# A gated attention and mixture-of-experts block: context held for all batches, a ring of eight experts instead of four, the expert loop written out

## The chip, the cores and the metric

The kernel runs on one core of one Trainium2 chip. The metric is the time of one execution in device microseconds, from three runs of which the median is given. The profile is of one execution of its own, and its span (first to last instruction) is a little shorter than that execution's time. Of the engines, PE is the matrix engine (PEld its weight loads), DVE the vector engine, ACT the scalar engine, POOL the GpSimd engine, and SP the queue that issues most of the transfers. All transfers, whoever issues them, run on the core's 16 DMA engines.

## The reference

Two residual steps on `x` of 8 batches x 128 rows x 256 columns, in float32:

```python
x = x + tanh(g_xattn) * xattn(layernorm(x), ctx, ctx)       # 8 batches, 128 channels as 8 heads of 16
x = x + tanh(g_ffn)   * ffn(layernorm(x), wg_router, w_gate, w_up, w_down, ws_gate, ws_up, ws_down)
```

`xattn` normalises each head's 16 channels of query and key, takes `softmax(5 * q k)` over 256 key columns, and sums the values with it. `ffn` takes the 1024 rows as tokens:

```python
scores = softmax(x2d @ wg_router.T)                 # 32 experts
topk_w, topk_idx = top_k(scores, 6)                 # each token goes to 6 experts
C = 2 * (T * 6 // 32)                               # 384 places per expert, in token order
g, u = xe @ w_gate[e], xe @ w_up[e]                 # 256 -> 176
ye = (silu(g) * u) @ w_down[e]                      # 176 -> 256
y = sum over the 6 experts of topk_w * ye  +  (silu(x2d @ ws_gate) * (x2d @ ws_up)) @ ws_down
```

## The kernel before

There are two stages with an overlap in the middle.

**Attention and routing** (up to about 101 us). A loop over steps `t` is written out on every engine with batches staggered: in step `t` PE makes the scores of batch `t`, weighs the values of `t - 1`, and turns, routes and places the tokens of `t - 2` (lines 446 to 484); ACT takes the exponentials; DVE normalises queries and keys of the batches ahead and finds each token's six experts and places (lines 998 to 1033). In DVE's step `t`, `ln1(t + 3)` (line 1021) stands ahead of `normalise(t + 2)` and of the routing of batch `t - 2`, and waits for POOL's `rstd(t + 3)`. POOL's own order (lines 1190 to 1196) is: `rstd(t + 3)`, one split of a shared weight for `t < 4`, and from `t = 3` on `scatter(t - 3)`, six indirect transfers that write the batch's rows of `zrow` to their places in `slot_rows` in HBM. So `scatter(0)` stands ahead of `rstd(7)`. `scatter(0)` first waits for all of the clearing (`s_init`), because places that no token takes must hold zeros and a token number out of range.

SP's order (lines 249 to 281) is: `x` of all batches and `ctx` of batches 0 to 3 (buffer `qc` has `QC = 4` places, whose first half holds the normalised query), constants, router and shared weights; three of the six clearing transfers (2560 KB each, from one SBUF row broadcast to `slot_rows`); then for batches 4 to 7 a wait for a free place in `qc`, the `ctx` load and, for all but the last, another clearing transfer; then two transfers that clear the accumulators; then, when all keys are turned and normalised, the weights of experts 0 to 3. When all scatters have landed it issues the slot rows of experts 0 to 3.

**Shared expert** (PE from about 102 to 138 us), beside which POOL finishes the scatters.

**The 32 experts** (138 to 297 us). Each expert takes two tiles of 128 slot rows. For expert `e` PE first turns the slot rows of `e + 1` (line 494, `turn_slots`), then makes gate and up of tile 0, turns and multiplies the hidden rows of `e - 1`, makes gate and up of tile 1, and so on (lines 561 to 572). Each product is three passes over high and low parts (line 408), so ACT makes the high part of every weight and row tile (lines 724, 750, 756, 761) and DVE the low part (lines 1043, 1049, 1076, 1082). DVE also multiplies the hidden values (line 1088) and scales the outputs (line 1097), and POOL adds them to one of two accumulators in HBM with an indirect transfer (line 1206), two per expert.

The weights (`wgu`, `wd`) and the slot rows (`slot`) lie in rings of `RING = 4` experts. SP (lines 291 to 300) loads the weights of expert `e + 4` when both parts of `e`'s down weight are made, and the slot rows of `e + 4` when both output tiles of `e` are scaled (`s_toka`, `s_ys[1]`). Those tiles are finished late in the work of `e + 1`, and the slot rows of `e + 4` are turned at the start of `e + 3`.

`experts` (line 235) writes out 5 experts, then loops 6 times over 4 experts with register arithmetic for semaphore counts and addresses, then writes out 3. At the end the two accumulators are read, added to `x2` and stored.

Of the kernel before, what the change touches and what calls it, by code (L numbers as in the profile page):

```python
# [13 lines left out]
P = 128  # L14
# [3 lines left out]
KC = 2  # L18
# [19 lines left out]
QC = 4  # L38
QK = 3
RING = 4  # L40
# [7 lines left out]
def flamingo_block_kernel(nc, x, ctx_kv, g_xattn, g_ffn, wg_router, w_gate, w_up, w_down,  # L48
# [4 lines left out]
    with ExitStack() as ctx:  # L53
# [6 lines left out]

        cst = sb("cst", [P, C_END])
# [23 lines left out]
        vm = sb("vm", [P, 3, 2, KC, P])  # L85
# [27 lines left out]

        wgu = sb("wgu", [P, RING, KC, 2 * F])
        tok_a = sb("tok_a", [P, RING, TILES], U32)

        def carve(flat, at, *shape):

            n = 1
            for d in shape:
                n *= d
            dims = dict(zip("abcd", shape))
            order = " ".join(dims)
            return flat[:, at:at + n].rearrange(f"p ({order}) -> p {order}", **dims), at + n

        probs_flat = probs[:, :, :, :, :].rearrange("p a b c d -> p (a b c d)")
        per = B // FIN_CHUNKS
        fin, _ = carve(probs_flat, 2 * RING * TILES * T, FIN_CHUNKS, TILES, per * T)  # L130
        ysc, at = carve(probs_flat, 0, RING, TILES, T)
# [6 lines left out]
        wd, _ = carve(qc[:, :, :, :].rearrange("p a b c -> p (a b c)"), 0, RING, 2, T)  # L138
        wd = wd[0:FH]
# [93 lines left out]
        PEEL = RING + 1  # L233

        def experts(eng, body):

            for e in range(PEEL):
                body(e, e % RING)
            groups = (E - PEEL) // RING
            with eng.Fori(0, groups) as i:  # L240
                for j in range(RING):
                    body(i * RING + (PEEL + j), (PEEL + j) % RING)
            for e in range(PEEL + groups * RING, E):
                body(e, e % RING)


        @block.sync
        def _(sp):
# [78 lines left out]
        def _(pe):  # L327
# [8 lines left out]
            def turn_v(b):  # L336
# [8 lines left out]
                for c in range(KC):  # L345
                    last = pe.transpose(t_ps[:, c, :], qc[:, b % QC, 1, c * P:(c + 1) * P], ident)
# [139 lines left out]
            def turn_slots(e, r, par):  # L486

                pe.wait_ge(s_x_in[r], e // RING * 16 + 16 if isinstance(e, int) else (e - r) * (16 // RING) + 16)
                if not (isinstance(e, int) and e < 2):
                    pe.wait_ge(s_xl, e - 1)  # L490
# [29 lines left out]
            def gate_up(e, r, par, t):  # L520
# [4 lines left out]
                if not (isinstance(e, int) and e == 0):  # L525
                    pe.wait_ge(s_h[t], e)
# [7 lines left out]
            def turn_hidden(e, t):  # L534
                pe.wait_ge(s_h[t], e + 1)
                if not (isinstance(e, int) and e == 0):
                    pe.wait_ge(s_hTl[t], e)
# [4 lines left out]
            def down(e, r, t):  # L542
# [4 lines left out]
                if not (isinstance(e, int) and e == 0):  # L547
                    pe.wait_ge(s_ys[t], e)
# [12 lines left out]
            def expert(e, r):  # L561
                first, final = isinstance(e, int) and e == 0, isinstance(e, int) and e == E - 1
# [11 lines left out]
            experts(pe, expert)  # L574
# [31 lines left out]
        def _(act):  # L606
# [19 lines left out]
            def squares(b):  # L626
                act.wait_ge(s_q, b + 1)
                if b >= 2:
                    act.wait_ge(s_ss, b - 1)
                act.activation(sq[:, b % 2, :], qc[:, b % QC, :, :].rearrange("p a n -> p (a n)"), ACT.Square).then_inc(s_sq, 1)  # L630
# [89 lines left out]
            def gate_up_high(e, r, par):  # L720
                act.wait_ge(s_w_in[r], e // RING * 48 + 48 if isinstance(e, int) else (e - r) * (48 // RING) + 48)
                if not (isinstance(e, int) and e < 2):
# [17 lines left out]
            def silu(e, t):  # L740
                act.wait_ge(s_gu[t], e + 1)
                if not (isinstance(e, int) and e == 0):
# [3 lines left out]
            def hidden_high(e, t):  # L746
                act.wait_ge(s_hps[t], e + 1)
                if not (isinstance(e, int) and e == 0):
# [3 lines left out]
            def slots_high(e, par):  # L752
                act.wait_ge(s_xps, e + 1)
                if not (isinstance(e, int) and e < 2):
# [3 lines left out]
            def down_high(e, r):  # L758
                if not (isinstance(e, int) and e == 0):
# [5 lines left out]
            def expert(e, r):  # L765
                first, final = isinstance(e, int) and e == 0, isinstance(e, int) and e == E - 1
# [11 lines left out]
            experts(act, expert)  # L778
# [13 lines left out]
        def _(dve):  # L792
# [14 lines left out]
            def ln1(b):  # L807
# [3 lines left out]
                if b >= QC:  # L811
                    dve.wait_ge(s_qkn, b - QC + 1)
                dve.tensor_scalar(qc[:, b % QC, 0, :], xs[:, b, :], mv1[:, b, 0:1], rstd1[:, b:b + 1],
                                  ALU.subtract, ALU.mult).then_inc(s_q, 1)

            def normalise(b):
# [4 lines left out]
                if b >= QK:  # L821
                    dve.wait_ge(s_sc, 2 * (b - QK + 1))
                dve.scalar_tensor_tensor(out=qkn[:, b % QK, 0, :], in0=rn[:, b % 2, T:2 * T], scalar=1 / NORM_EPS / UNSHIFT,
                                         in1=qc[:, b % QC, 1, :], op0=ALU.min, op1=ALU.mult)

                for a in range(2):
                    last = dve.scalar_tensor_tensor(out=qkn[:, b % QK, 1 + a, :], in0=rn[:, b % 2, 0:T], scalar=norm_cap[a],
                                                    in1=qc[:, b % QC, 0, :], op0=ALU.min, op1=ALU.mult)
# [210 lines left out]
            def gate_up_low(e, r, par):  # L1039
                dve.wait_ge(s_gh, e + 1)  # L1040
                if not (isinstance(e, int) and e < 2):
# [3 lines left out]
            def slots_low(e, par):  # L1045
                dve.wait_ge(s_xh, e + 1)
                if not (isinstance(e, int) and e < 2):
# [24 lines left out]
            def down_low(e, r):  # L1072
                dve.wait_ge(s_dh, e + 1)
                if not (isinstance(e, int) and e == 0):
# [3 lines left out]
            def hidden_low(e, t):  # L1078
                dve.wait_ge(s_hTh[t], e + 1)
                if not (isinstance(e, int) and e == 0):  # L1080
# [3 lines left out]
            def hidden(e, t):  # L1084
                dve.wait_ge(s_sg[t], e + 1)
                if not (isinstance(e, int) and e == 0):
# [6 lines left out]
            def scale_y(e, r, t):  # L1093
# [3 lines left out]
                dve.tensor_scalar(ysc[:, r, t, :], bank[6 + t][:, 0:T], slot_weight(e, r, t), None, ALU.mult).then_inc(s_ys[t], 1)  # L1097

            def scale_first_y(e, r):
# [4 lines left out]
                dve.tensor_copy(tok_a[:, r, :], slot[:, r, :, R_TOK].bitcast(U32)).then_inc(s_toka, 1)  # L1104


            def expert(e, r):
                first, final = isinstance(e, int) and e == 0, isinstance(e, int) and e == E - 1
# [15 lines left out]
            experts(dve, expert)  # L1124
# [23 lines left out]
        def _(pool):  # L1148
# [49 lines left out]
            def add_rows(e, r, t):  # L1198

                pool.wait_ge(s_ys[t], e + 1)  # L1200
                if t == 0:
                    pool.wait_ge(s_toka, e + 1)
                    if not (isinstance(e, int) and e < 2):
                        pool.wait_ge(s_acc[r % 2], e // 2 * 32 if isinstance(e, int) else (e - r) * 16 + r // 2 * 32)
                pool.sem_inc(s_added[t], 1)
                pool.indirect_dma_start(  # L1206
                    out=acc_dram[r % 2][:, :], out_offset=bass.IndirectOffsetOnAxis(ap=tok_a[:, r, t:t + 1], axis=0),
                    in_=ysc[:, r, t, :], in_offset=None, compute_op=ALU.add).then_inc(s_acc[r % 2], 16)
# [5 lines left out]
            def expert(e, r):  # L1214
                if not (isinstance(e, int) and e == 0):
# [68 lines left out]
```

## Time and profile before

| | |
|---|---|
| median of three runs (lowest to highest) | 322.07 us (314.16 to 324.41) |
| the profiled execution: time, span | 318.5 us, 316.7 us |
| instructions | 7078 |
| busy: PE, PEld, DVE, ACT, POOL | 79%, 64%, 67%, 54%, 52% |
| moved by DMA | 69.09 MB, 218 GB/s over the span |
| mean granted clock of PE | 0.93 of full |
| last of the chain of waits, largest share | DMA `xs<-slot_rows`, 16% |

Busy shares are over the whole span and mix the stages. The page's chain is the work that ended last, followed back step by step to what released it. A DMA share is the time that packets took over the time of 16 engines; overlapping packets can take it over 1.

### The profile page before, as it was taken

What the parts mean: (1) busy time and instruction counts of PE and PEld (TensorE: products, weight loads), DVE (VectorE), ACT (ScalarE), POOL (GpSimd) and SP (SyncE); (2) the same over time, 40 slices, a digit from 0 to 9 for tenths busy, and PEclk for the clock granted to TensorE, in tenths of its full rate; (3) what the DMA queues carried; (4) which work ended last, traced back from release to release, by engine and by line L of the source; (5) the groups of instructions that cost most, each with busy time, mean ns of one, the idle gap of its engine ahead of it and who ended that gap; (6) DMA issues with size and microseconds to landing.
All of it is one profiled execution on the core that took longest, in us unless ns stands there. A gap on an engine that the chain in (4) does not pass through costs nothing.

```text
span 316.7 us, 7078 instructions
## 1 busy us (share of the span) xinstructions
PE 249.3 (79%) x2084; PEld 203.2 (64%) x2084; DVE 213.1 (67%) x600; ACT 170.3 (54%) x367; POOL 163.9 (52%) x146
## 2 busy tenths in 40 slices
PE   0568879949989789989799899899998888979300
PEld 0233445524555679979789798798898887869200
DVE  2350386644566765569789888889988878887306
ACT  4374576845665464446466566566666655654100
POOL 3240342487667766004657566576576656566800
PEclk9985989987999989999999999999999999999755
DMA  7999999943594323504999999999999999894676
GB/s 204 314 395 374 367 364 360 360 167 127 158 299 165 135 104 126 168 2 108 248 210 229 262 208 240 245 197 260 229 216 265 223 221 219 210 217 47 70 214 203
DMA packets 65351, 69.09 MB, mean 218 GB/s; under 512 B 4656, under 2 KB 63664, under 8 KB 65328
## 3 DMA queue, kind: packets, MB, share of 16 engines
q1 hardware_dynamic: 53520, 52.54, 54.6%
q0 software_dynamic: 11520, 16.26, 24.6%
q8 instruction: 12, 0.20, 0.3%
q14 instruction: 11, 0.09, 0.1%
q10 hardware_dynamic: 288, 0.00, 0.0%
HBM read 33.40 MB, written 35.39 MB: 217 GB/s over the span
## 4 chain that ended last, share of the span: by engine, by line
PE 38%; DMA 24%; DVE 13%; issue 10%; ACT 10%; POOL 2%; DVEq 1%; POOLq 1%; SPq 0%; ACTq 0%
DMA xs<-slot_rows 16%; PE score_ps L408 12%; PE bank L408 6%; DMA qc<-in_ctx_dram 5%; PE bank L376 5%; PE score_ps L358 5%; PE score_ps L494 4%; ACT parts_a L724 3%; ACT probs L636 3%; DVE probs L1097 2%; PE bank L334 2%; DMA acc<-probs,tok_a 2%; DVE parts_b L1082 2%; POOL slot_rows L1179 1%; PE bank L539 1%
## 5 line engine op out<-in xcount | busy, mean ns | idle before, releaser
L1206 POOL DMA_INDIRECT acc<-probs,tok_a x64 | 99.3, 1551 | 76.8 <-DVE tok_a L1104 64.7
L408 PE MATMUL score_ps<-parts_a 128*128 128x352 f32 x256 | 74.1, 333 | 0.4 <-issue 0.4
L408 PE MATMUL bank<-parts_a,parts_b 88*128 88x256 f32 x384 | 61.0, 295 | 1.1 <-DVE parts_b L1082 1.0
L1179 POOL DMA_INDIRECT slot_rows<-zrow,dest x48 | 47.8, 996 | 22.1 <-issue 12.7
L408 PEld LDWEIGHTS bank<-parts_a,parts_b 88*128 88x128 f32 x384 | 49.5, 190 | 1.6 <-issue 1.5
L408 PEld LDWEIGHTS score_ps<-parts_a 128*128 128x128 f32 x256 | 46.4, 188 | 0.7 <-issue 0.6
L408 PE MATMUL score_ps<-parts_a,parts_b 128*128 128x352 f32 x128 | 41.0, 321 | 0.0
L744 ACT ACTIVATE probs<-score_ps 128x176 f32<-128x176 f32 x64 | 20.3, 317 | 32.3 <-PE score_ps L408 32.3
L756 ACT CAST parts_a<-score_ps 128x512 fp32r<-128x512 f32 x32 | 18.8, 587 | 33.4 <-PE score_ps L494 33.4
L636 ACT ACTIVATE probs<-score_ps 128x2048 f32<-128x2048 f32 x16 | 30.0, 1875 | 12.3 <-PE score_ps L358 11.8
L494 PE MATMUL score_ps<-cst,xs 128*128 128x128 f32 x128 | 20.7, 284 | 16.2 <-DMA xs<-slot_rows 15.5
L1043 DVE TENSOR_TENSOR parts_a<-wgu,parts_a 128x704 fp32r<-128x704 f32 x32 | 28.6, 892 | 7.3 <-ACT parts_a L724 7.2
L1049 DVE TENSOR_TENSOR parts_b<-score_ps,parts_a 128x512 fp32r<-128x512 f32 x32 | 22.0, 688 | 15.1 <-ACT parts_a L756 14.7
L1097 DVE TENSOR_SCALAR probs<-bank,xs 128x256 f32<-128x256 f32 x64 | 30.4, 475 | 1.0 <-issue 0.6
L494 PEld LDWEIGHTS score_ps<-cst,xs 128*128 128x128 f32 x128 | 13.6, 141 | 21.5 <-DMA xs<-slot_rows 16.5
L1082 DVE TENSOR_TENSOR parts_b<-bank,parts_b 88x256 fp32r<-88x256 f32 x64 | 26.6, 416 | 0.1
L724 ACT CAST parts_a<-wgu 128x704 fp32r<-128x704 f32 x32 | 25.0, 780 | 0.0
L539 PE MATMUL bank<-cst,probs 128*88 128x128 f32 x128 | 24.4, 271 | 0.0
L408 PEld LDWEIGHTS score_ps<-parts_a,parts_b 128*128 128x128 f32 x128 | 24.3, 190 | 0.0
L358 PE MATMUL score_ps<-qkn 32*128 32x256 f32 x256 | 22.1, 467 | 2.7 <-ACT probs L636 2.7
L750 ACT CAST parts_b<-bank 88x256 fp32r<-88x256 f32 x64 | 23.6, 368 | 0.1
L334 PE MATMUL bank<-sq,cst 128*128 128x512 f32 x16 | 12.4, 865 | 13.5 <-ACT sq L630 13.5
(114 smaller groups left out, 395.9 us busy)
## 6 DMA issues: line engine op xcount, KB each, us to landing
slot_rows<-empty SPq DMA_DIRECT2D x6, 2560.0 KB, 14.5
xs<-slot_rows SPq DMA_DIRECT2D x32, 320.0 KB, 3.5
wgu<-in_L_ffn_w_gate_dram SPq DMA_DIRECT2D x32, 176.0 KB
wgu<-in_L_ffn_w_up_dram SPq DMA_DIRECT2D x32, 176.0 KB
qc<-in_L_ffn_w_down_dram SPq DMA_DIRECT2D x32, 176.0 KB
acc<-zero_row SPq DMA_DIRECT2D x2, 1152.0 KB, 10.6
probs<-acc SPq DMA_DIRECT2D x8, 256.0 KB, 4.0
xs<-in_x_dram SPq DMA_DIRECT2D x8, 128.0 KB, 3.4
```

Of the source, the lines that this page charges most:

```text
L358: last = pe.matmul(pair_ps[:, i, c * T:(c + 1) * T], qkn[q, b % QK, 0, c * P:(c + 1) * P], qkn[q, b % QK, 1 + a, :], start=True, stop=True)
L408: mm = pe.matmul(ps, x_part, w_part, start=first and i == 0, stop=last and i == 2)
L494: last = pe.transpose(bank[par][:, k * P:(k + 1) * P], slot[:, r, t, c * P:(c + 1) * P], ident)
L539: last = pe.transpose(bank[4 + t][0:FH, c * P:(c + 1) * P], h[:, t, c * FH:(c + 1) * FH], ident)
L636: act.activation(probs[:, b % 2, a, :, :], pair_ps, ACT.Exp, scale=ALPHA * UNSHIFT * UNSHIFT).then_inc(s_p, 1)
L724: act.copy(wgu_r[:, par, 0, :, :], wgu[:, r, :, :]).then_inc(s_gh, 1)
L750: act.copy(hT_r[:, t, 0, :], bank[4 + t][0:FH, 0:2 * P]).then_inc(s_hTh[t], 1)
L1043: dve.tensor_tensor(wgu_r[:, par, 1, :, :], wgu[:, r, :, :], wgu_r[:, par, 0, :, :].bitcast(F32), ALU.subtract).then_inc(s_gl, 1)
L1082: dve.tensor_tensor(hT_r[:, t, 1, :], bank[4 + t][0:FH, 0:2 * P], hT_r[:, t, 0, :].bitcast(F32), ALU.subtract).then_inc(s_hTl[t], 1)
L1097: dve.tensor_scalar(ysc[:, r, t, :], bank[6 + t][:, 0:T], slot_weight(e, r, t), None, ALU.mult).then_inc(s_ys[t], 1)
L1179: pool.indirect_dma_start(out=slot_dram[:, :], out_offset=bass.IndirectOffsetOnAxis(ap=dest[:, b, k:k + 1], axis=0), in_=zrow[:, b, :], in ...
L1206: pool.indirect_dma_start(out=acc_dram[r % 2][:, :], out_offset=bass.IndirectOffsetOnAxis(ap=tok_a[:, r, t:t + 1], axis=0), in_=ysc[:, r, ...
```

## The change

1. `QC` is gone: `qc` has a place for each of the 8 batches, and all `ctx` loads are issued with the `x` loads, ahead of the clearing, with no wait. The six clearing transfers are issued in one run.
2. `RING` is 8: weights, slot rows and their semaphores. The ring of weights takes the memory of the attention's buffers (`qc`, `sq`, `rn`, `qkn`, `vm`), now carved from one tensor `arena`. The slot ring stays over `xs`. The scaled outputs and token numbers keep four places (`YR = 4`).
3. Since the weights lie over `vm` too, SP waits for the last weighted values (`s_pv`) before it loads the first weights.
4. The expert loop is written out for all 32 experts on all engines and on SP; waits and addresses become constants.

```diff
-QC = 4
-RING = 4
+RING = 8
+YR = 4
...
-        qc = sb("qc", [P, QC, 2, T])
-        sq = sb("sq", [P, 2, 2 * T])
-        rn = sb("rn", [P, 2, 2 * T])
-        qkn = sb("qkn", [P, QK, 3, T])
+        arena = sb("arena", [P, max(B * 2 * T + 4 * 2 * T + QK * 3 * T + 6 * KC * P, RING * (KC * 2 * F + 2 * T))])
+        qc, at = carve(arena[:, :], 0, B, 2, T)
+        sq, at = carve(arena[:, :], at, 2, 2 * T)
+        rn, at = carve(arena[:, :], at, 2, 2 * T)
+        qkn, at = carve(arena[:, :], at, QK, 3, T)
+        vm, _ = carve(arena[:, :], at, 3, 2, KC, P)
...
+        wgu, at = carve(arena[:, :], 0, RING, KC, 2 * F)
+        wd = carve(arena[:, :], at, RING, 2, T)[0][0:FH]
+        tok_a = sb("tok_a", [P, YR, TILES], U32)
...
                 sp.dma_start(xs[:, b, :], x[b]).then_inc(s_in[b], 16)
-                if b < QC:
-                    sp.dma_start(qc[:, b, 1, :], ctx_kv[b]).then_inc(s_in[b], 16)
+                sp.dma_start(qc[:, b, 1, :], ctx_kv[b]).then_inc(s_in[b], 16)
...
             sp.wait_ge(s_row0, 2)
-            for i in range(FILLS - 3):
+            for i in range(FILLS):
                 clear_slots(i)
-            for b in range(QC, B):
-                sp.wait_ge(s_vT, b - QC + 1)
-                sp.wait_ge(s_qkn, b - QC + 1)
-                sp.dma_start(qc[:, b % QC, 1, :], ctx_kv[b]).then_inc(s_in[b], 16)
-                if b < B - 1:
-                    clear_slots(FILLS - 3 + b - QC)
...
             sp.wait_ge(s_qkn, B)
+            sp.wait_ge(s_pv, B)
             for e in range(RING):
                 load_weights(sp, e, e, s_w_in[e])
...
-            with sp.Fori(0, E // RING - 1) as i:
-                for r in range(RING):
-
-                    sp.wait_ge(s_dh, i * RING + (r + 1))
-                    sp.wait_ge(s_dl, i * RING + (r + 1))
-                    load_weights(sp, i * RING + (r + RING), r, s_w_in[r])
-
-                    sp.wait_ge(s_toka, i * RING + (r + 1))
-                    sp.wait_ge(s_ys[1], i * RING + (r + 1))
-                    load_slots(sp, i * RING + (r + RING), r, TILES, 0, s_x_in[r])
+            for e in range(RING, E):
+
+                sp.wait_ge(s_dh, e - RING + 1)
+                sp.wait_ge(s_dl, e - RING + 1)
+                load_weights(sp, e, e % RING, s_w_in[e % RING])
+
+                sp.wait_ge(s_toka, e - RING + 1)
+                sp.wait_ge(s_ys[1], e - RING + 1)
+                load_slots(sp, e, e % RING, TILES, 0, s_x_in[e % RING])
...
-            experts(pe, expert)
+            for e in range(E):
+                expert(e, e % RING)
...
                 dve.wait_ge(s_rstd1, b + 1)
-                if b >= QC:
-                    dve.wait_ge(s_qkn, b - QC + 1)
-                dve.tensor_scalar(qc[:, b % QC, 0, :], xs[:, b, :], mv1[:, b, 0:1], rstd1[:, b:b + 1],
+                dve.tensor_scalar(qc[:, b, 0, :], xs[:, b, :], mv1[:, b, 0:1], rstd1[:, b:b + 1],
...
-                dve.tensor_scalar(ysc[:, r, t, :], bank[6 + t][:, 0:T], slot_weight(e, r, t), None, ALU.mult).then_inc(s_ys[t], 1)
+                dve.tensor_scalar(ysc[:, e % YR, t, :], bank[6 + t][:, 0:T], slot_weight(e, r, t), None, ALU.mult).then_inc(s_ys[t], 1)
```

The same replacement of `experts(...)` is made on ACT, DVE and POOL.

## Rows read from the trace of the kernel before

**Rows 1.** Stretches: start:end and length, busy of each engine, PE clock, DMA share, GB/s.

```profile
16.00:24.00 8.00, 4.98 (x38) 2.91 (x30) 4.11 (x10) 5.88 (x10) 3.19 (x4) 0.81 1.06 394
64.00:72.00 8.00, 3.31 (x46) 2.13 (x42) 4.02 (x18) 2.94 (x6) 6.15 (x9) 0.80 0.38 138
151.13:285.03 133.90, 119.18 (x864) 112.24 (x864) 115.70 (x272) 79.91 (x189) 84.08 (x55) 1.00 0.98 229
```

**Rows 2.** The chain of waits in the expert stage: start us, us, what.

```profile
151.13 0.66 PE score_ps L494 x4
...
196.79 3.39 DMA xs<-slot_rows
...
238.96 0.65 PE score_ps L494 x4
...
243.42 0.66 PE score_ps L494 x4
...
285.03 0.66 PE score_ps L494 x4
```

**Rows 3.** What PE waited for from 143 to 296 us: total us, times, longest.

```profile
PE score_ps L494 <- DMA xs<-slot_rows: 15.5, 23, 1.9
PE bank L408 <- DVE parts_b L1082: 1.0, 1, 1.0
```

**Rows 4.** What DVE waited for in the same stretch.

```profile
DVE parts_a L1043 <- ACT parts_a L724: 6.8, 29, 0.3
```

**Rows 5.** DMA queues from 145 to 285 us: packets, MB, share of 16 engines.

```profile
q1 hardware_dynamic: 27772, 24.11, 62.1%
q0 software_dynamic: 8057, 7.34, 33.7%
q8 instruction: 2, 0.03, 0.1%
q14 instruction: 4, 0.03, 0.1%
```

**Rows 6.** SP's issues in order of time: start us, us to issue, what, how many.

```profile
2.59 0.43 SPq L255 DMA_DIRECT2D qc<-in_ctx_dram  x1
...
43.67 1.24 SPq L265 DMA_DIRECT2D slot_rows<-empty  x1
...
83.85 0.37 SPq L223 DMA_DIRECT2D wgu<-in_L_ffn_w_gate_dram  x1
...
126.78 1.91 SPq L231 DMA_DIRECT2D xs<-slot_rows  x4
143.03 0.39 SPq L223 DMA_DIRECT2D wgu<-in_L_ffn_w_gate_dram  x1
```

**Rows 7.** The clearing issued between 43 and 45 us: KB, us to landing.

```profile
slot_rows<-empty SPq DMA_DIRECT2D x1, 2560.0 KB, 14.1
```

**Rows 8.** POOL in order of time: start us, us, what, idle before it.

```profile
58.92 1.41 POOL L1179 DMA_INDIRECT slot_rows<-zrow,dest  x1 [4.59 <-DVE dest L949]
...
124.20 0.97 POOL L1179 DMA_INDIRECT slot_rows<-zrow,dest  x1 [0.30 <-issue]
```

**Rows 9.** DVE in order of time.

```profile
51.84 0.28 DVE L926 TENSOR_SCALAR zrow<-kept,wrec,tg 128x32 f32<-128x32 f32 x1
...
67.71 0.41 DVE L813 TENSOR_SCALAR qc<-xs,mv,rstd 128x256 f32<-128x256 f32 x1 [5.02 <-POOL rstd L1158]
```

**Rows 10.** The chain of waits in the attention.

```profile
29.74 12.71 DMA qc<-in_ctx_dram
```

**Rows 11.** All DMA from 10 to 58 us.

```profile
DMA packets 14238, 17.68 MB, mean 368 GB/s; under 512 B 237, under 2 KB 14234, under 8 KB 14234
```

**Rows 12.** PE's weighing of values from 86 to 104 us: duration, first and last start.

```profile
L376 PE MATMUL bank<-probs,cst x96: 378/379/404, 87.3 to 100.6; 128*32 128x256 f32 x96
```

**Rows 13.** ACT and PE where the expert stage begins.

```profile
133.11 0.80 ACT L724 CAST parts_a<-wgu 128x704 fp32r<-128x704 f32 x1
135.57 0.60 PE L494 MATMUL score_ps<-cst,xs 128*128 128x128 f32 x4
```

More of the change, by code:

```diff
@@ L486, in turn_slots @@
             def turn_slots(e, r, par):
-                pe.wait_ge(s_x_in[r], e // RING * 16 + 16 if isinstance(e, int) else (e - r) * (16 // RING) + 16)
-                if not (isinstance(e, int) and e < 2):
+                pe.wait_ge(s_x_in[r], e // RING * 16 + 16)
+                if e >= 2:
                     pe.wait_ge(s_xl, e - 1)
@@ L524, in gate_up @@
                     pe.wait_ge(s_xl, e + 1)
-                if not (isinstance(e, int) and e == 0):
+                if e >= 1:
                     pe.wait_ge(s_h[t], e)
@@ L535, in turn_hidden @@
                 pe.wait_ge(s_h[t], e + 1)
-                if not (isinstance(e, int) and e == 0):
+                if e >= 1:
                     pe.wait_ge(s_hTl[t], e)
@@ L546, in down @@
                 pe.wait_ge(s_hTl[t], e + 1)
-                if not (isinstance(e, int) and e == 0):
+                if e >= 1:
                     pe.wait_ge(s_ys[t], e)
@@ L561, in expert @@
             def expert(e, r):
-                first, final = isinstance(e, int) and e == 0, isinstance(e, int) and e == E - 1
+                first, final = e == 0, e == E - 1
                 if not final:
@@ L720, in gate_up_high @@
             def gate_up_high(e, r, par):
-                act.wait_ge(s_w_in[r], e // RING * 48 + 48 if isinstance(e, int) else (e - r) * (48 // RING) + 48)
-                if not (isinstance(e, int) and e < 2):
+                act.wait_ge(s_w_in[r], e // RING * 48 + 48)
+                if e >= 2:
                     act.wait_ge(s_gu[TILES - 1], e - 1)
@@ L741, in silu @@
                 act.wait_ge(s_gu[t], e + 1)
-                if not (isinstance(e, int) and e == 0):
+                if e >= 1:
                     act.wait_ge(s_h[t], e)
@@ L747, in hidden_high @@
                 act.wait_ge(s_hps[t], e + 1)
-                if not (isinstance(e, int) and e == 0):
+                if e >= 1:
                     act.wait_ge(s_y[t], e)
@@ L753, in slots_high @@
                 act.wait_ge(s_xps, e + 1)
-                if not (isinstance(e, int) and e < 2):
+                if e >= 2:
                     act.wait_ge(s_gu[TILES - 1], e - 1)
@@ L758, in down_high @@
             def down_high(e, r):
-                if not (isinstance(e, int) and e == 0):
+                if e >= 1:
                     act.wait_ge(s_y[0], e)
@@ L765, in expert @@
             def expert(e, r):
-                first, final = isinstance(e, int) and e == 0, isinstance(e, int) and e == E - 1
+                first, final = e == 0, e == E - 1
                 if not final:
@@ L776, in expert @@
                 hidden_high(e, 0)
-            experts(act, expert)
+            for e in range(E):
+                expert(e, e % RING)
             hidden_high(E - 1, 1)
@@ L1040, in gate_up_low @@
                 dve.wait_ge(s_gh, e + 1)
-                if not (isinstance(e, int) and e < 2):
+                if e >= 2:
                     dve.wait_ge(s_gu[TILES - 1], e - 1)
@@ L1046, in slots_low @@
                 dve.wait_ge(s_xh, e + 1)
-                if not (isinstance(e, int) and e < 2):
+                if e >= 2:
                     dve.wait_ge(s_gu[TILES - 1], e - 1)
@@ L1073, in down_low @@
                 dve.wait_ge(s_dh, e + 1)
-                if not (isinstance(e, int) and e == 0):
+                if e >= 1:
                     dve.wait_ge(s_y[0], e)
@@ L1079, in hidden_low @@
                 dve.wait_ge(s_hTh[t], e + 1)
-                if not (isinstance(e, int) and e == 0):
+                if e >= 1:
                     dve.wait_ge(s_y[t], e)
@@ L1085, in hidden @@
                 dve.wait_ge(s_sg[t], e + 1)
-                if not (isinstance(e, int) and e == 0):
+                if e >= 1:
                     dve.wait_ge(s_hps[t], e)
@@ L1122, in expert @@
                     scale_y(e - 1, (r - 1) % RING, 1)
-            experts(dve, expert)
+            for e in range(E):
+                expert(e, e % RING)
             hidden_low(E - 1, 1)
@@ L1214, in expert @@
             def expert(e, r):
-                if not (isinstance(e, int) and e == 0):
+                if e >= 1:
                     for t in range(TILES):
                         add_rows(e - 1, (r - 1) % RING, t)
-            experts(pool, expert)
+            for e in range(E):
+                expert(e, e % RING)
             for t in range(TILES):
```

53 lines of the change are left out of this document (19 added, 34 removed).

## The prediction, made before the change was timed

> **What bounds the kernel now.** I read the stretches first, since the busy shares of the page mix stages. From 16 to 24 us the DMA engines are full (share 1.06, 394 GB/s) while PE has work for 5 of 8 us; from 64 to 72 us PE has 3.3 us of work and the DMA little; in the expert stage PE is busy 119.2 of 133.9 us, DVE 115.7, and the DMA share is 0.98 [rows 1]. So three things stand near their limit in the experts, and the chain must say which is last. It shows PE's turning of slot rows beginning, again and again, the moment a load of slot rows lands; one such load is shown, 3.39 us [rows 2]. PE's list of waits agrees: 15.5 us in 23 waits for slot rows, and 1.0 us for anything else [rows 3].
>
> The mechanism is in the ring. The slot rows of `e + 4` may be issued only when both outputs of `e` are scaled, late in `e + 1`, and are turned at the start of `e + 3`: between them lies one expert's work, which must hold a landing of 3.4 us or more. From turning expert 4's rows at 151.13 to turning expert 31's at 285.03 are 27 experts in 133.90 us, 4.96 us each [rows 2]. Where the load was there in time, one turn follows another after 243.42 - 238.96 = 4.46 us [rows 2]; the chain has two more such pairs, of 4.45 and 4.43.
>
> In the attention the chain names a `ctx` load, 12.71 us [rows 10], queued behind the clearing. That is the tempting reading. I think it is wrong to count it as a gain, and say why below.
>
> **Part 1, the experts' ring.** With eight places the rows of `e + 8` are issued late in `e + 1` and turned in `e + 7`: five experts, over 20 us, for the same landing. PE's wait of 15.5 us goes. What is late next is PE or DVE itself. PE's busy time is 119.18 / 27 = 4.41 us an expert [rows 1]; DVE's is 115.70 / 27 = 4.29, and it waits for ACT's high weights 6.8 us in 29 times, 0.23 each [rows 4], which no ring removes: 4.52. The unstalled pairs say 4.46. I take 4.48: 27 x (4.96 - 4.48) = 13.0 us, and 0.8 us for the wait ahead of expert 4 itself, 13.8 together. Ends: all of the 15.5 us of waits, or, at 4.60 an expert, 9.7 + 0.8 = 10.5 us.
>
> Does the DMA allow it? In 140 us, q1 (loads) took 62.1% and q0 (the adds) 33.7% [rows 5]. With about 28 sets of loads in that stretch that is 0.621 x 140 / 28 = 3.1 us a set, plus 0.337 x 140 / 28.5 = 1.66 us of adds: 4.8 us an expert by these packet times, over PE's 4.48. So steady running would be bound by the DMA. But it isn't steady: eight sets are in before the first release at 143.03 [rows 6], so 24 remain. At 4.8 us each the last lands near 143 + 24 x 4.8 = 258 us, where PE at 4.48 wants it at 151 - 0.8 + 27 x 4.48 = 271. The DMA would have to take over 5.3 us a set to matter. The price of the DMA's limit is therefore 0, covered by the four sets loaded early.
>
> **Part 2, those four sets.** The added wait for `s_pv` puts the first weights after PE's last weighing, at 100.6 + 0.4 = 101 us [rows 12], where they began at 83.85 [rows 6]. Behind that wait on SP stand all the weights and the slot rows. Weights are 24 issues of under 0.5 us each and at most 8 x 3.1 = 25 us of DMA (that counts the slot rows too), so they are in by 126; ACT wants the first at 133.11 [rows 13]. The slot rows still go out when the scatters have landed, at 126.78, and expert 0's lead the queue; PE turns them at 135.57 [rows 13], against about 131 for a landing. Cost 0, with 4.5 us of cover. Scatters may share the engines with more loads; POOL issues them one every 1.39 us (47 steps from 58.92 to 124.20 [rows 8]), and the 4.5 us cover a slip of them too. Ends: 0 and, if the landings slip by 7 us, 2.5.
>
> **Part 3, context ahead.** Follow POOL. The weights that batch 0's scatter needs are ready at 51.84 [rows 9], but the scatter starts at 58.92 [rows 8]. The row names a DVE result as the releaser, but what fits is the last clearing transfer: issued 43.67 [rows 6], landed 14.1 us later [rows 7], 57.8. Behind the six scatter issues stands `rstd(7)`; DVE's `ln1(7)` waits 5.02 us for it, to 67.71 [rows 9], and everything of later steps waits behind `ln1(7)` on DVE. With context early, the engines reach that same point some 15 us sooner and wait there longer. The attention is held by the clearing, not by `ctx`. The clearing is held by bytes: the engines are full from 10 to 58 us, and the same bytes must move before its end. So the gain is what the queue's efficiency gives: the run averages 368 GB/s [rows 11], and reached 394 with clearing alone [rows 1]. 17.68 MB at 394 would take 44.9 instead of 48 us, 3.1 less. Against it: four more loads ahead of the first clearing, 0.43 us of SP each [rows 6], 1.7 us if the DMA runs dry meanwhile. I take 1.0 us of gain, between -3.1 and +1.7. PE's restart at about 70 us already comes with the clock partly at its lower level of 1.2 GHz (0.80 granted in that stretch, of 2.4 [rows 1]); it had idled just before. A longer idle repeats that, cost 0.
>
> **Part 4, the loop written out.** Nothing in the trace shows a cost of the loop: apart from slot rows PE waited 1.0 us in all of it [rows 3]. 0, with ends in the rivals.
>
> In the expert stretch, with six jumps back, the two instruction queues, q8 and q14, fetched 2 and 4 blocks [rows 5]; a jump back fetched nothing that can be seen. The Trainium skill (Runtime: NRT & Kernel Launch, Instruction fetch mechanics) says that a taken branch out of the two fetched pages stalls the engine, and prefers full unrolling; by it there would be a gain beyond the sum.
>
> **Sum.** -13.8 - 1.0 = -14.8 us. The profiled execution took 318.5, so 303.7. The three runs' median is 322.07, 3.6 above it; the same saving gives 307.3. I predict 307.
>
> **Rivals.**
> - *The next dependency binds at once.* DVE's slots and weights come from ACT, and the waits for slot rows may have hidden a loop among PE, ACT and DVE of 4.75 us. Against it: three unstalled pairs at 4.43 to 4.46. But each followed a stall, in which DVE could catch up, and no two unstalled ones follow each other. Saving 27 x 0.21 + 1.8 = 7.5: 314.6.
> - *The adds suffer.* Loads queued deeper make the adds land later; POOL waits for the add of two experts ago, DVE for POOL, PE for DVE. For: both queues together are near 1. Against: two experts' time, 9 us, covers one add. At 0.3 us an expert, 32 x 0.3 = 9.6: saving 5.2, 316.9.
> - *The ring doesn't relieve.* If some other event gates the slot loads, PE's wait stays and only the 1.0 us and the first four experts' waits (at most 2 x 1.9) go: 317 to 321.
> - *The front gives more.* If the 12.71 us of `ctx` were truly on the path, say half of it, 6.4 us more: 301. Or the jumps back did cost; nearest price is one fetched block: 2 blocks in 0.1% of 16 engines x 140 us are about 1.1 us each, six of them 6.6 us: 301 as well. Against both stand the clearing's landing and the missing waits.
> - *Slower: instruction fetches.* The trace holds 6 blocks for the 11 experts written or held as code in that stretch [rows 5]; 31 experts make about 17, 11 more. Each passes through full DMA engines. If each stopped its engine on the path for as long as a slot load takes, 3.4 us, that is 37 us: 322 - 14.8 + 37 = 344. It turns the change slower from 14.8 / 11 = 1.35 us on the path each. Against it: the six that are there leave PE with 1.0 us of other waits in all.
>
> **How the numbers follow.** Forecast 0.60; next dependency 0.13; adds 0.07; no relief 0.06; more gain 0.09; fetches 0.05. The range: from 300, which holds the front at its better end (302 to 303 by the median) and the profiled execution's basis, to 316, which takes in the rival of the next dependency and the worse ends of parts 1 to 3 (322.07 - 10.5 + 1.7 + 2.5 = 315.8). Within 2% of before is 315.6 to 328.5, about what can be told from no change. Faster: 0.60 + 0.09 + half of 0.13 and a little of the adds, 0.77. Same: 0.18. Slower: 0.05.
>
> **What would show it.** After: PE's waits for slot rows nearly gone, with turns 4.4 to 4.6 us apart over two and more experts in a row; weights issued from 101 us in one run; q1's loads ended 15 to 20 us before the last expert; the first scatter between 56 and 61 us, DVE waiting for `rstd(7)` for nearly 20 us instead of 5; `ctx` gone from the chain, with clearing or POOL in its place. It is wrong if turns stay over 4.7 apart, if the first scatter moves by more than 3 us, or if a wait of PE's code appears between experts.

## The result and the profile after

The changed kernel took 301.64 us in the median of four runs (300.42 to 302.94), against 320.34 for the kernel before; the ratio is 0.9535, 95% interval 0.9398 to 0.9671. Forecast was 307, in a range of 300 to 316. Its profiled execution took 302.94 us with a span of 300.8, against 318.5 and 316.7: 15.6 us less. That is near the forecast's 14.8, but partly by luck: the ring gave 6.8 us more than its term, and a longer tail of adds at the end, for which the sum had nothing, took 5.7 us back. By the medians the saving is 18.7 us. The forecast of 307 also held 3.6 us by which the median before lay above the profiled execution (322.07 against 318.5); after the change the median lies 1.3 us below the profiled execution. That spread between executions, and no mechanism, is 4.9 of the 5.7 us between the 307.3 of the sum and 301.64.

The terms are easiest to see from the stretches, as in [rows 1] (start:end and length, busy of PE, PEld, DVE, ACT, POOL, PE clock, DMA share, GB/s), of the kernel after:

```profile
10.00:58.00 48.00, 40.25 (x427) 21.16 (x427) 24.40 (x86) 34.68 (x58) 11.80 (x18) 0.89 1.03 360
...
60.00:70.00 10.00, 0.48 (x12) 0.00 (x0) 0.89 (x3) 0.45 (x1) 7.65 (x9) 0.74 0.75 257
...
70.00:80.00 10.00, 8.19 (x84) 4.56 (x88) 6.41 (x28) 5.85 (x13) 7.56 (x9) 0.75 0.33 120
...
150.00:205.00 55.00, 55.00 (x417) 54.00 (x417) 53.29 (x131) 38.30 (x91) 38.76 (x25) 1.00 1.07 263
```

In the expert stage PE has no gap left: 55 of 55 us. The DMA engines, which in [rows 1] moved 229 GB/s at a share of 0.98, now move 263 at 1.07. So 0.98 was not their limit. In the attention PE stands nearly still from 60 to 70 us.

Two more stretches, of the front, before and after:

```profile
10.00:14.00 4.00, 0.75 (x2) 0.50 (x2) 2.06 (x6) 2.00 (x5) 0.62 (x2) 1.00 1.01 320
14.00:50.00 36.00, 28.33 (x264) 14.60 (x262) 15.03 (x39) 21.59 (x33) 9.77 (x13) 0.81 1.05 374
```

```profile
10.00:14.00 4.00, 0.86 (x1) 0.50 (x2) 2.06 (x6) 1.76 (x5) 0.79 (x2) 1.00 0.85 235
14.00:50.00 36.00, 31.39 (x322) 16.39 (x320) 17.26 (x55) 25.84 (x41) 11.01 (x16) 0.86 1.05 373
```

With all context loads ahead, SP issues the first clearing transfer at 11.67 instead of 9.77 us, and from 10 to 14 us the DMA engines move less, 235 against 320 GB/s. From 14 to 50 us the rate is the same.

The chain of waits in the expert stage (start us, us, what) answers to [rows 2]:

```profile
145.32 0.44 PE score_ps L473 x4
...
149.56 0.44 PE score_ps L473 x4
...
153.79 0.44 PE score_ps L473 x4
...
158.02 0.44 PE score_ps L473 x4
```

Turn follows turn after 4.23 or 4.24 us, where before it was 4.96 on average. A load of slot rows isn't in the chain any more, and no wait for one in PE's list ([rows 3] had 15.5 us). SP and the ends of the other engines, in order of time:

```profile
101.59 0.37 SPq L223 DMA_DIRECT2D arena<-in_L_ffn_w_gate_dram  x1
...
126.96 4.37 SPq L231 DMA_DIRECT2D xs<-slot_rows  x8
...
244.20 0.37 SPq L231 DMA_DIRECT2D xs<-slot_rows  x1
...
284.09 7.94 SPq L293 DMA_DIRECT2D probs<-acc  x8
```

```profile
275.17 0.48 DVE L1076 TENSOR_SCALAR probs<-bank,xs 128x256 f32<-128x256 f32 x1
```

```profile
60.50 1.23 POOL L1159 DMA_INDIRECT slot_rows<-zrow,dest  x1 [11.52 <-issue]
...
123.42 0.97 POOL L1159 DMA_INDIRECT slot_rows<-zrow,dest  x1 [0.30 <-issue]
...
282.17 1.55 POOL L1186 DMA_INDIRECT acc<-probs,tok_a  x1 [0.30 <-issue]
284.02 1.54 POOL L1186 DMA_INDIRECT acc<-probs,tok_a  x1 [0.30 <-issue]
```

The last output is scaled by 275.65 us (275.17 + 0.48), and the last add is issued only at 284.02, 8.4 us later. Before, the two rows read:

```profile
296.55 0.48 DVE L1097 TENSOR_SCALAR probs<-bank,xs 128x256 f32<-128x256 f32 x1
```

```profile
299.69 1.54 POOL L1206 DMA_INDIRECT acc<-probs,tok_a  x1 [0.31 <-issue]
```

that is 2.7 us. The account is then: start of the experts 0.8 us earlier (expert 1's rows turned at 137.62, before at 138.43); from there to the last scaled output 20.6 us less; the adds' backlog 5.7 more; the end, from the last add on, 0.2 less. Together 15.9 us of span. The first of these terms is not clear of the spread: in the five other profiles with the same front and eight or six places, below, those rows are turned at 137.65 to 139.89 us.

### The profile page after: what moved, and what is told of

Its sections match the earlier page's. It is cut to its first block, busy times and chain, and to the rows that moved or that the text cites. A ratio compares the mean times of both kernels' runs of the same rounds, so it can differ in the third digit from the quotient of the medians.

```text
span 300.8 us, 6620 instructions
## 1 busy us (share of the span) xinstructions
PE 240.0 (80%) x2084; PEld 200.5 (67%) x2084; DVE 206.8 (69%) x600; ACT 169.9 (56%) x367; POOL 168.3 (56%) x146
## 4 chain that ended last, share of the span: by engine, by line
PE 39%; DMA 16%; SPq 12%; POOL 11%; issue 10%; DVE 6%; ACT 4%; POOLq 1%; DVEq 0%; ACTq 0%
PE score_ps L387 16%; PE bank L387 11%; SPq L250 9%; POOL acc L1186 9%; DMA acc<-probs,tok_a 9%; DMA slot_rows<-empty 7%; PE score_ps L473 3%; PE score_ps L337 3%; PE bank L518 2%; PE bank L355 2%; ACT probs L616 2%; POOL slot_rows L1159 2%; SPq L240 1%; SPq L239 1%; PE bank L395 1%
## 5 line engine op out<-in xcount | busy, mean ns | idle before, releaser
L1186 POOL DMA_INDIRECT acc<-probs,tok_a x64 | 104.4, 1632 | 56.7 <-DVE tok_a L1083 25.0
L1022 DVE TENSOR_TENSOR parts_a<-arena,parts_a 128x704 fp32r<-128x704 f32 x32 | 28.5, 891 | 4.5 <-ACT parts_a L704 0.8
L704 ACT CAST parts_a<-arena 128x704 fp32r<-128x704 f32 x32 | 25.0, 780 | 0.0
L337 PE MATMUL score_ps<-arena 32*128 32x256 f32 x256 | 22.0, 466 | 2.7 <-ACT probs L616 2.7
L1055 DVE TENSOR_TENSOR parts_a<-arena,parts_a 88x512 fp32r<-88x512 f32 x32 | 21.6, 676 | 0.2 <-ACT parts_a L741 0.2
L313 PE MATMUL bank<-arena,cst 128*128 128x512 f32 x16 | 11.8, 827 | 12.3 <-ACT arena L610 12.3
L1067 DVE TENSOR_TENSOR probs<-score_ps,probs 128x176 f32<-128x176 f32 x64 | 21.1, 330 | 0.7 <-ACT probs L724 0.7
## 6 DMA issues: line engine op xcount, KB each, us to landing
acc<-zero_row SPq DMA_DIRECT2D x2, 1152.0 KB, 14.8
```

The source lines that it names most:

```text
L337: last = pe.matmul(pair_ps[:, i, c * T:(c + 1) * T], qkn[q, b % QK, 0, c * P:(c + 1) * P], qkn[q, b % QK, 1 + a, :], start=True, stop=True)
L704: act.copy(wgu_r[:, par, 0, :, :], wgu[:, r, :, :]).then_inc(s_gh, 1)
L1022: dve.tensor_tensor(wgu_r[:, par, 1, :, :], wgu[:, r, :, :], wgu_r[:, par, 0, :, :].bitcast(F32), ALU.subtract).then_inc(s_gl, 1)
L1186: pool.indirect_dma_start(out=acc_dram[r % 2][:, :], out_offset=bass.IndirectOffsetOnAxis(ap=tok_a[:, e % YR, t:t + 1], axis=0), in_=ysc[: ...
```

## The experiments

Nine kernels ran in twelve runs, in three jobs on three chips. Each job has its own runs of the kernel before, so across jobs ratios compare better than times.

**Ring back to four.**

```diff
-RING = 8
+RING = 4
```

> The changed kernel with the ring set back to 4 places, context ahead and loop written out as changed. My theory (all of the gain in the expert stage is the ring's): turns of slot rows about 4.9 us apart again, PE's waits for slot rows near 15 us, time within 2 us of the kernel before (318 to 322). Rival (context ahead or the written-out loop gives a good part): under 314.

Measured: 319.86 us, ratio 1.0119 (1.0049 to 1.019). PE's waits:

```profile
PE score_ps L473 <- DMA xs<-slot_rows: 16.3, 20, 2.4
```

So the whole gain is the ring's. The other parts together gave nothing, and by this interval cost some 2 to 6 us (0.5% to 1.9%). That is as expected for PE's waits; the time is 2.2 us above the kernel before of its job. The chain of this kernel also shows a pair of turns without a stall between, 4.43 us apart:

```profile
158.68 0.66 PE score_ps L473 x4
...
163.11 0.44 PE score_ps L473 x4
```

The timeline has the same two turns:

```profile
158.68 0.66 PE L473 MATMUL score_ps<-cst,xs 128*128 128x128 f32 x4 [2.35 <-DMA xs<-slot_rows]
...
162.94 0.60 PE L473 MATMUL score_ps<-cst,xs 128*128 128x128 f32 x4
```

They start 4.26 us apart. PE's products overlap: in a full pipeline a turn starts 0.16 or 0.17 us before the product ahead of it ends. The chain counts the second turn only from that end, 163.11, and so makes its start later and its length 0.44. The first turn waited, overlaps with nothing and has its true start in both views. A pair that begins with a stall thus looks 0.17 us longer in the chain than it is.

**Context late again.**

```diff
-                sp.dma_start(qc[:, b, 1, :], ctx_kv[b]).then_inc(s_in[b], 16)
+                if b < 4:
+                    sp.dma_start(qc[:, b, 1, :], ctx_kv[b]).then_inc(s_in[b], 16)
...
-            for i in range(FILLS):
+            for i in range(FILLS - 3):
                 clear_slots(i)
+            for b in range(4, B):
+                sp.wait_ge(s_vT, b - 3)
+                sp.wait_ge(s_qkn, b - 3)
+                sp.dma_start(qc[:, b, 1, :], ctx_kv[b]).then_inc(s_in[b], 16)
+                if b < B - 1:
+                    clear_slots(FILLS - 7 + b)
```

> The changed kernel with SP's old order: context of batches 4 to 7 between the clearing transfers, each behind its two waits, in buffers that are free anyway. My theory (the attention is held by the clearing through the first scatter and rstd of batch 7, so context ahead gives nothing): 300 to 303 us, first scatter between 58 and 61 us. Rival (the 12.7 us that the chain put on a context load were on the path, at least half): 307 or more.

Measured: 297.53 us, ratio 0.9424 (0.9343 to 0.9504), below the range that I gave. Removing the context part of the change does no harm; if anything it helps. Its stretch from 70 to 80 us, to be held against the one of the changed kernel:

```profile
70.00:80.00 10.00, 9.44 (x126) 5.47 (x126) 6.66 (x33) 7.02 (x14) 7.56 (x9) 1.00 0.35 125
```

PE's clock is at its higher level throughout, 2.4 GHz, where the changed kernel has 0.75 over the same stretch, a mixture with 1.2 GHz. DVE's wait for `rstd(7)`, with the kernel changed and with context late:

```profile
69.11 0.41 DVE L792 TENSOR_SCALAR arena<-xs,mv,rstd 128x256 f32<-128x256 f32 x1 [11.67 <-POOL rstd L1138]
```

```profile
67.86 0.41 DVE L799 TENSOR_SCALAR arena<-xs,mv,rstd 128x256 f32<-128x256 f32 x1 [2.58 <-POOL rstd L1145]
```

Both go on at nearly the same time, 1.25 us apart. The context loads decide only how long the engines stand still before it.

**The register loop kept.** The experts run as before in `experts(...)`, with a ring of eight (9 written out, 2 passes of 8, 7 written out):

```diff
-            for e in range(E):
-                expert(e, e % RING)
+            experts(pe, expert)
```

> Ring of 8 and context ahead, but the experts in a register loop as before (9 written out, 2 passes of 8, 7 written out). My theory (the loop costs nothing that ends on the path): within 1 us of the changed kernel, 301 to 303, turns 4.23 us apart. Rival (jumps back and register waits cost): turns 4.3 or more apart inside the loop, 304 to 308.

Measured: 301.96 us, ratio 0.9549 (0.9481 to 0.9617). In the stretch that holds both passes:

```profile
160.00:260.00 100.00, 100.00 (x758) 98.21 (x757) 97.06 (x239) 69.88 (x167) 79.18 (x48) 1.00 1.04 249
```

PE has no gap, so writing out the loop gives no time (a loop of four experts a pass with a ring of eight was not run). The Trainium skill (Runtime: NRT & Kernel Launch, Instruction fetch mechanics) prefers full unrolling, since a taken branch out of the fetched pages stalls. Here a loop of two passes on each engine cost nothing that the stretch or the time shows.

**rstd of batch 7 ahead of the first scatter.**

```diff
-                if t + 3 < B:
+                if t + 3 < B and t != 4:
                     rstd(t + 3, *ln1)
                 if t < 4:
                     split_shared(t)
+                if t == 3:
+                    rstd(7, *ln1)
```

> The changed kernel with one step of POOL moved: rstd of batch 7 ahead of the first scatter instead of behind it. My theory (with context early, the attention stands still only because that step is queued behind the scatter that waits for the clearing): DVE's wait of 11.7 us for it goes, the attention ends about 11 us earlier (near 92 us), the scatters end where they did (near 124 us), since POOL issues them back to back from 60.5 us, and they with the slot rows' landing set the start of the experts: at 130 to 132 us instead of 137.6. Time 295 to 297. Rival (POOL's scatters or PE hold the attention anyway): 300 to 302.

Measured: 294.34 us, the median of four from 290.71 to 300.53, too spread for an interval. Expert 1's rows were turned at 130.28 us, as expected; the last scatter was issued at 120.94, earlier than the expected 124. It was run again with more rounds:

> Context ahead and rstd of batch 7 ahead of the first scatter, once more in five rounds, since two of its four times lay above the others. My theory: most runs 290 to 293 us, those above it with a later tail of adds. Rival (295 or more is its usual time, so that it is no better than with context late): median 295 to 297.

Measured: 292.8 us (290.49 to 294.89), ratio 0.9148 (0.9089 to 0.9207). The median is where it was expected, but three of the six times lie above 293. It beats both kernels. DVE's wait is gone, and the chain shows what is last before the experts now:

```profile
121.75 2.88 DMA slot_rows<-zrow,dest
...
124.69 3.01 DMA xs<-slot_rows
...
127.83 1.08 PE score_ps L473 x4
```

The scatters' landing and the first slot load end the wait, as expected; PE waits 5.0 us for them there (3.7 in the profile of the run before). The price of POOL's order is 7 to 8 us: 292.8 against the 300.03 that the changed kernel takes in the same job (below). The changed kernel leaves that on the table.

**The changed kernel again, and both orders at once.**

> The changed kernel itself once more, so that the next three stand beside it on the same chip. Expected: 300 to 303 us; start of the experts near 138 us, 138 us from there to the last scaled output whatever the tail; the tail from there to the last add between 3 and 9 us, if it depends on how adds and loads meet rather than on the code.

Measured: 302.94 us, ratio 0.9492 (0.9417 to 0.9566). Start of the experts (expert 1's turn) 139.69; last scaled output 277.25 + 0.48, last add 282.40: 4.7 us, where the first profile had 8.4.

> Both orders at once: context of batches 4 to 7 between the clearing transfers, and POOL's rstd of batch 7 ahead of the first scatter. With context ahead and rstd first the fast runs were near 291 us. My theory (once rstd is out of the scatter's shadow, the context loads are what the attention waits for, so context ahead pays only then): the attention ends 3 to 6 us later than with context ahead, experts from 132 to 134 us, time 293 to 296. Rival (late context is never worse, since the scatters bound both): 290 to 292.

Measured: 295.72 us, ratio 0.9235 (0.9173 to 0.9298). Experts from 133.85, where with context ahead they began at 130.28 and 131.57 in the two profiles. So context ahead seems to pay once `rstd(7)` stands first: 0.9148 against 0.9235, though from two jobs and with intervals that overlap. With context late POOL gets to the first scatter only at 64.58 us, behind `rstd(7)`, which DVE's statistics of the last batch must precede:

```profile
63.23 0.22 POOL L1143 TENSOR_SCALAR ve<-mv 128x1 f32<-128x1 f32 x1 [6.33 <-DVE mv L789]
...
64.58 1.22 POOL L1166 DMA_INDIRECT slot_rows<-zrow,dest  x1 [0.47 <-issue]
```

**No reloading of weights.** Left out: the weight loads of experts 8 to 31, which compute with those of experts 0 to 7.

```diff
             for e in range(RING, E):
-
-                sp.wait_ge(s_dh, e - RING + 1)
-                sp.wait_ge(s_dl, e - RING + 1)
-                load_weights(sp, e, e % RING, s_w_in[e % RING])
...
-                act.wait_ge(s_w_in[r], e // RING * 48 + 48)
+                act.wait_ge(s_w_in[r], 48)
```

> The changed kernel that leaves out the weight loads of experts 8 to 31: they compute with the weights of experts 0 to 7, so the output is not the reference's. That takes away nearly two thirds of the bytes that q1 moves in the loop. My theory (the last adds come late because they share full DMA engines with the loads; PE itself isn't slowed): turns stay 4.23 us apart, POOL's waits for landed adds go, the last add is issued within 3 us of the last scaled output instead of 8.4, time 294 to 297. Rival (POOL is late by its own issue time of 1.55 to 2.08 us an add): tail stays at 6 to 9 us, time 300 to 302.

Measured: 299.06 us, ratio 0.9368 (0.9312 to 0.9424), 3.9 us below the changed kernel of its job but outside both ranges that I gave. Last scaled output 276.29 + 0.48, last add 279.59: 2.8 us, as expected. PE isn't faster (138 us from start to last scaled output, as with all loads). The adds' packets (queue q0) took 47.2% of the engines' time from 150 to 205 us, where with all loads they took 40.1% for nearly the same work: this share doesn't measure how much room is left. On the adds see also the next.

**A ring of six.** `RING = 6`, with the semaphore counts that follow from it.

> The changed kernel with a ring of 6. My theory (with 6 places a slot load has three experts' time, 12.7 us, for a landing of about 5, and by DMA times of 4.75 us a set the last set lands near 143 + 26 x 4.75 = 267 us, where PE wants it at 138 + 30 x 4.23 = 265): turns 4.23 us apart for most of the way, with small waits for slot rows at most near the end; time within 2 us of the changed kernel. Rival (the four extra places are all needed, as the DMA is the bound): 305 or more.

Measured: 300.83 us, ratio 0.9411 (0.931 to 0.9511). PE doesn't wait for slot rows; six places do what eight do. And the last add is 2.8 us behind the last output here too, with all loads made and the DMA share 0.94 from 242 to 265 us. So the short backlog without the reloads doesn't prove that the loads were the cause of the long one. The kernels with the loop kept and with `rstd(7)` first (its first run) also ended 2.8 us behind, with eight places and all loads.

**Context late and the changed kernel in one job.**

> The changed kernel in five rounds, to stand beside the next three on one chip. Expected 300 to 304 us, PE clock of 0.65 to 0.77 from 70 to 80 us as in every run with context ahead and rstd of batch 7 behind the first scatter.

Measured: 300.03 us, ratio 0.9404 (0.9342 to 0.9466); clock 0.75 from 70 to 80 us, as expected.

> Context late, as in the second experiment, beside the changed kernel in the same job. My theory (context ahead makes PE idle some 12 us just before the first rows are placed, so it resumes at the lower clock on the path, and the clearing lands about a microsecond later): faster than the changed kernel by 2 to 5 us, clock 1.00 from 70 to 80 us, shared expert started near 100.6 instead of 103 us. Rival (the first difference was between two chips): within 1 us of it.

Measured: 298.84 us, ratio 0.9359 (0.9296 to 0.9422), so 1.2 us faster, less than I expected, and the intervals overlap. The experts did start 2.7 us earlier (134.94 against 137.65) with the shared expert at 100.46 instead of 103.18; but the last add was 6.5 us behind the last output instead of 4.7. Of the 2.7 us, 1.3 are there already when DVE gets `rstd(7)` (67.75 against 69.08), as the first scatter came sooner; the other 1.4 are won after it, where the clock differs.

**Ring of six with rstd first.**

> The same with a ring of 6. My theory (six places are enough, and the adds then keep up better): as the run before or up to 3 us faster, last add within 3 us of the last scaled output. Rival (with the experts starting 8 us sooner the DMA engines, full with loads, run out of lead): waits for slot rows in the last experts, 2 to 5 us slower.

Measured: 293.9 us, ratio 0.9155 (0.9088 to 0.9222), the same as with eight. PE waited for no slot rows but the first; the backlog was 6.5 us, not under 3. The first half of my reason for six held, the second didn't: places beyond six give nothing, but fewer don't shorten the tail.

## Why the prediction was right, and which steps were not

**The mechanism of part 1 held; its size did not.** Of the four-place ring I said that its landings end PE's waits, and with four places PE's waits and the time came back (the first experiment). But I took 4.48 us an expert and it was 4.23, which is worth 27 x 0.25 = 6.8 us. The step that failed is the period without waits, and all three readings behind it were too long. The pairs of turns 4.43 to 4.46 us apart [rows 2] were read from the chain. The timeline of the kernel before has, for two of them:

```profile
238.96 0.65 PE L494 MATMUL score_ps<-cst,xs 128*128 128x128 f32 x4 [0.82 <-DMA xs<-slot_rows]
243.42 0.66 PE L494 MATMUL score_ps<-cst,xs 128*128 128x128 f32 x4
...
254.76 0.66 PE L494 MATMUL score_ps<-cst,xs 128*128 128x128 f32 x4 [1.88 <-DMA xs<-slot_rows]
259.04 0.60 PE L494 MATMUL score_ps<-cst,xs 128*128 128x128 f32 x4
```

The second pair starts 4.28 us apart, the third (269.97 and 274.24) 4.27, against 4.45 and 4.43 in the chain. In the first, 4.46 apart, the second turn is 0.66 long and starts 0.02 us after the product ahead of it ends, not 0.16 before: it was held up too, for too short a time to be listed as a wait. So the trace before already showed 4.27, worth 27 x (4.96 - 4.27) = 18.6 us, nearly the 19.6 that the 27 turns gained (27 x 0.73).

PE's busy time of 4.41 us an expert was no floor either; without stalls it is 4.23. What fits is that it counts the overlap lost at each stall. By that the 15.5 us of waits, my upper end, were too little: each took some 0.2 us with it beyond its idle time. And I added to DVE's busy time the 0.23 us an expert that it waited for ACT [rows 4], "which no ring removes". It did: that wait shrank to

```profile
DVE parts_a L1022 <- ACT parts_a L704: 0.4, 2, 0.3
```

It was an echo of PE's stalls; that it came through the order of ACT's and DVE's work is my reading and was not tested apart. The rival of the next dependency at 4.75 us falls with it.

**The DMA step reached its result on a wrong premise.** I read the share of 0.96 to 0.98 and 4.8 us a set as the engines' limit, and let the four early sets cover it. But the loads were issued every 4.23 us until 244.20, at 263 to 268 GB/s, and nothing waited for them. Packet times add up to a share near 1 while the engines still have room. The six-place ring shows that at least two of the four sets loaded early weren't needed either. The last load was issued 19.5 us before the last turn (263.69), within the 15 to 20 forecast.

**Part 2, cost 0, held.** Weights went out from 101.59 us, the first slot rows at 126.96, and PE waited for neither.

**Part 3 was right in its argument; its term of 1.0 us came out (0.8) without its cause.** The first scatter, and with it `rstd(7)`, ends the wait; context does not. Moving that one step confirms it (7 to 8 us). DVE's wait for `rstd(7)` was 11.67 us and not nearly 20: DVE was there 5.3 us sooner (57.44 against 62.69), not 15. I expected 1.0 us of gain from a steadier clearing; the first scatter came at 60.50 instead of 58.92, 1.6 us later, at the other end of my bounds, with 360 GB/s instead of 368 [rows 11]. The clearing's own rate didn't rise (373 against 374 GB/s from 14 to 50 us); what I had put against the gain, the context loads ahead of the first clearing, came true (235 against 320 GB/s from 10 to 14 us). The experts of the first profile began 0.8 us sooner even so, because POOL, which had waited 4.2 us for DVE's rows between scatters, waited 1.8 us, and issued the 48 scatters in 62.9 instead of 65.3 us. The sum had no such term, and the second profile of the changed kernel doesn't show it (4.5 us of such waits, 65.3 again): that the first came out near 1.0 is luck.

"A longer idle repeats that, cost 0" holds against the kernel before, which had the lower clock as well (0.72 from 70 to 80 us, against 0.75). It doesn't hold against late context with eight places (1.00), where the shared expert starts 2.7 us sooner, 1.4 of it won after `rstd(7)`. That a longer standstill is the cause fits the seven profiles with context ahead and `rstd(7)` behind (0.64 to 0.77) and the two with context late (1.00), but the clock was not varied alone.

**Part 4, cost 0, held**, and both rivals on code fell: jumps back cost nothing that a run shows, and written-out code with 17 and 16 fetched blocks on q8 and q14, where before it were 12 and 11, leaves PE without a gap.

**The rival of the adds came half true.** I priced it as a wait that reaches PE. It never did; what it reached is the end. In all profiles the last add is 2.7 to 2.8, 4.7, 6.5 or 8.4 us behind the last output, in steps of 1.85 us, which is one add of POOL with its gap: zero, one, two or three adds of backlog. POOL's waits from 143 to 285 us in the changed kernel:

```profile
POOL acc L1186 <- DVE probs L1076: 10.2, 10, 1.9
POOL acc L1186 <- DMA acc<-probs,tok_a: 8.3, 7, 2.2
```

Before, those for landed adds were 0.9 us, from 143 to 296. The last long one is at 241.78 us:

```profile
241.78 1.73 POOL L1186 DMA_INDIRECT acc<-probs,tok_a  x1 [2.25 <-DMA acc<-probs,tok_a]
243.81 1.54 POOL L1186 DMA_INDIRECT acc<-probs,tok_a  x1 [0.30 <-issue]
245.66 2.08 POOL L1186 DMA_INDIRECT acc<-probs,tok_a  x1 [0.30 <-issue]
248.05 1.54 POOL L1186 DMA_INDIRECT acc<-probs,tok_a  x1 [0.30 <-issue]
```

From there on POOL is nearly without idle time but its gaps of 0.30 us, and doesn't catch up: adds of 2.08 and 1.54 us alternate, and a pair with its gaps takes 4.23 us, an expert's time, until the experts end near 271. Before, nearly all adds took 1.54 to 1.60 us. What makes every other one 2.08 in the faster kernels the traces don't tell. The Trainium skill (DMA: Bandwidth & Descriptors, Issuing engines are not separate DMA queues) says that transfers of all queues interleave on the same 16 engines. Longer waits for landed adds beside more loads fit that but don't show it: the six-place ring waited 0.3 us for them, with the same loads. And a backlog of two adds stood at the end of the last experiment, with six places, and none in the first six-place ring. Which of POOL's delays is left over at the end stays open. It is worth up to 5.7 us, and is most of why the 21.4 us won by the last output became 15.9.

## What to carry to other kernels

When a ring's wait is to be removed, look for a stretch in which the pipeline ran full before and after, and take starts from the timeline: the chain shows an overlapped instruction only from the end of the one ahead. Small waits among the other engines may be echoes of the stall. Before giving a load more lead, ask what each engine queues behind the wait that it ends: here one tiny step behind a scatter cost 7 to 8 us, and early context without moving it gave nothing. When the middle of a kernel gets faster, read the queue that drains last.

## What the hardware showed unexpectedly

- A DMA share of 0.98 at 229 GB/s was no limit: with the same transfers asked for sooner it was 1.07 at 263 GB/s, and 1.08 at 268 from 205 to 232 us.
- A stall on PE cost more than the idle time listed for it: 27 turns gained 19.6 us where the list had 15.5 us of waits. What fits is that the overlap with the product ahead is lost too (by the profile, which measures PE's starts but models its ends): turns of four 128 x 128 products take 0.60 us in a full pipeline and start 0.16 us before the product ahead ends; after a stall they take 0.65 to 0.66 and overlap with nothing.
- The sum of packet times is no measure of load: the adds' queue took 40.1% of 16 engines with all loads and 47.2% with most of the weight loads left out, for nearly the same adds (3.33 and 3.41 MB).
- From 14 to 50 us, most of it clearing, the DMA engines moved 372 to 377 GB/s whether the six clearing transfers went in one run or with context loads between them. In one run the first scatter came later (60.50, 60.18, 60.48 us in three profiles of the changed kernel against 58.92, 59.29, 59.14), as the clearing began 1.9 us later, behind four more small loads.
- From 70 to 80 us PE's granted clock was 0.64 to 0.77 where PE had just stood still for 11 to 12 us, 0.72 after 4.7 us, and 1.00 after 2.2 to 2.5 us.
